# The last four units of a layernorm tail moved from VectorE to ScalarE and GpSimd

### Which function is being tuned?

```python
xn = _layernorm(x)                        # no gain, no bias
# _L0_attn_ref, after the four projections and the chunked cumsum
retrieved = (mem_real * cos(qp) + mem_imag * sin(qp)) / math.sqrt(dim)
out = einsum('bsd,ed->bse', _layernorm(retrieved, ln_g, ln_b), Wo) + bo
# _L0_ffn_ref
logits = sigmoid(einsum('bth,eh->bte', X, Wr))
topk_vals, topk_I = top_k(logits.transpose(0, 2, 1), k)    # k = 128 of 1024
...                                       # gather, qkv, rope, attention, Wo, scatter-add
x = x + _L0_attn_ref(xn, ...) + _L0_ffn_ref(xn, ...)
```

### Which lines change?

For units 60 to 63, ScalarE negates the squared mean and forms the variance with two small activations that read the PSUM column, and scales the two halves of the projection into `y_sb`. GpSimd adds the constant row to both halves in place ahead of the DMA. VectorE's variance and its two scale-and-add instructions are gone for these units. PE's waits still count `final_done`, which ScalarE now raises.

```diff
@@ scalar, step
+                def last_variance(v):
+
+                    act.wait_ge(msq_done, v + 1)
+                    nc.scalar.activation(neg_sq[:, v % 2, :], m_sq[:, v % 2, :], ACT.Copy, scale=-1.0).then_inc(neg_done, 1)
+                    act.wait_ge(neg_done, v - UNITS + 5)
+                    act.wait_ge(var_done, v)
+                    act.wait_ge(ve2_done, v - 1)
+                    for t in range(2):
+                        op = nc.scalar.activation(var2[:, v % 2, t:t + 1], out_banks(v, 0)[:, t, D + 1:D + 2], ACT.Identity,
+                                                  scale=1.0 / D, bias=neg_sq[:, v % 2, t:t + 1])
+                    op.then_inc(var_done, 1)
+
+                def last_scaling(v):
+
+                    act.wait_ge(rstd2_done, v + 1)
+                    act.wait_ge(final_done, 2 * v)
+                    act.wait_ge(y_added[v // 2 % 2], 16 * (v // 4))
+                    for t in range(2):
+                        nc.scalar.activation(y_sb[:, v // 2 % 2, 2 * (v % 2) + t, :], out_banks(v, 0)[:, t, 0:D], ACT.Copy,
+                                             scale=rstd2[:, v % 2, t:t + 1]).then_inc(final_done, 1)
...
                     mean_square()
+                    if has(s, UNITS, UNITS + 4):
+                        last_variance(s - 4)
+                    if has(s, UNITS + 1, UNITS + 5):
+                        last_scaling(s - 5)
@@ vector, step
-                has_pair, has_final, had_unit = has(s, -7, UNITS - 7), has(s, 5, UNITS + 5), has(s, 1, UNITS + 1)
+                has_pair, has_final, had_unit = has(s, -7, UNITS - 7), has(s, 5, UNITS + 1), has(s, 1, UNITS + 1)
...
                 if s is not None and s > UNITS:
-                    variance(m - 1, u - 1)
                     for r in range(2 * (s - UNITS - 1), 2 * (s - UNITS)):
                         top_round(r)
@@ gpsimd, step
+                if has(s, UNITS + 1, UNITS + 5) and s is not None:
+                    v = s - 5
+                    pool.wait_ge(final_done, 2 * v + 2)
+                    rows = y_sb[:, v // 2 % 2, 2 * (v % 2):2 * (v % 2) + 2, :]
+                    nc.gpsimd.tensor_tensor(rows, rows, const_row[:, :].unsqueeze(1).to_broadcast([P, 2, D]), ALU.add
+                                            ).then_inc(y_ready, 1)
                 if m % 2 == 0 and has(s, 6, UNITS + 6):
...
+                    if s is not None and s > UNITS + 1:
+                        pool.wait_ge(y_ready, s - UNITS)
```

More of the change, by code:

```diff
@@ L135, in build @@
         rstd2 = sb("rstd2", [P, 2, 2])
+        neg_sq = sb("neg_sq", [P, 2, 2])
         lg_sb = sb("lg_sb", [2 * E, 2, HALF])
@@ L226, in build @@
             "probt_mm", "probt_done", "av_mm", "av_done", "xp_mm", "denom_done", "scale_done", "xp_done")]
+        neg_done, y_ready = sem("neg_done"), sem("y_ready")
         block = ctx.enter_context(nc.Block())
```

### What does the profiler show before the change?

How to read it: one execution, slowest core, us unless ns; L and a number is a source line. 1 busy time by engine, 2 the same in 40 slices (tenths; PEclk the granted TensorE clock), 3 DMA queues, 4 the chain that set the end, 5 groups by cost and what they waited for, 6 DMA issues and landing times.

```text
span 1010.4 us, 17682 instructions
## 1 busy us (share of the span) xinstructions
PE 862.2 (85%) x4708; PEld 704.7 (70%) x4708; DVE 873.0 (86%) x2334; ACT 697.9 (69%) x1595; POOL 783.4 (78%) x748
## 2 busy tenths in 40 slices
PE   8899999999999999999962039999888888888881
PEld 7577777777777777777752039999777777777770
DVE  5899999999999999999989958998777777777771
ACT  6999999999999999999840016666555555555550
POOL 3588989999999999898871047888888888888885
PEclk9999999999999999999985559999999999999996
DMA  9668777787777788765552325555555555555654
GB/s 329 194 167 207 181 184 154 182 205 187 189 160 168 200 198 189 176 138 99 95 127 42 125 72 99 98 101 98 95 98 98 99 99 96 98 97 97 99 91 52
DMA packets 80747, 138.41 MB, mean 137 GB/s; under 512 B 23849, under 2 KB 61250, under 8 KB 80450
## 3 DMA queue, kind: packets, MB, share of 16 engines
q0 software_dynamic: 35840, 73.42, 43.2%
q1 hardware_dynamic: 43234, 62.94, 19.5%
q10 hardware_dynamic: 1632, 1.57, 0.5%
HBM read 69.75 MB, written 91.23 MB: 159 GB/s over the span
## 4 chain that ended last, share of the span: by engine, by line
POOL 22%; PE 13%; DVE 8%; issue 6%; ACT 2%; DMA 1%; SPq 0%; DVEq 0%; ACTq 0%; POOLq 0%
POOL out_x L1100 14%; POOL wide L1094 8%; PE kq_banks L500 5%; DVE x_sb L715 2%; DVE top L713 2%; DVE found L911 2%; PE proj_banks L516 2%; PE bank L528 1%; PE bank L533 1%; PE kq_banks L523 1%; PE bank L506 1%; PE kq_banks L379 1%; DMA wide<-xn_rows,row_ids 1%; PE bank L398 1%; PE proj_banks L415 1%
## 5 line engine op out<-in xcount | busy, mean ns | idle before, releaser
L1100 POOL DMA_INDIRECT out_x<-retr,row_ids x128 | 203.9, 1593 | 40.8 <-issue 36.9
L379 PE MATMUL kq_banks<-xn_split,w_split 128*128 128x512 f32 x768 | 194.5, 402 | 1.3 <-DVE frac L756 1.3
L1094 POOL DMA_INDIRECT wide<-xn_rows,row_ids x128 | 126.0, 984 | 80.2 <-DVE row_ids L919 41.5
L500 PE MATMUL kq_banks<-xn_split,w_split 128*128 (+1 forms) x768 | 169.1, 356 | 0.2 <-ACT sq_area L662 0.2
L379 PEld LDWEIGHTS kq_banks<-xn_split,w_split 128*128 128x128 f32 x768 | 139.6, 188 | 30.7 <-issue 2.1
L827 DVE TENSOR_TENSOR_SCAN w_nat<-bank,wide 128x1024 f32<-128x1024 bf16 x64 | 146.0, 2282 | 0.0
L415 PE MATMUL proj_banks<-wo_c,retr 128*128 128x257 f32 x496 | 135.8, 400 | 9.2 <-DVE row_area L744 9.2
L500 PEld LDWEIGHTS kq_banks<-xn_split,w_split 128*128 128x128 f32 x768 | 130.5, 192 | 0.8 <-ACT sq_area L662 0.6
L398 PE MATMUL bank<-xn_split,w_split 128*128 128x512 f32 x384 | 106.0, 411 | 19.4 <-DVE wide L799 18.7
L668 ACT ACTIVATE w_split<-kq_banks 128x256 fp32r<-128x256 f32 x128 | 49.0, 383 | 93.5 <-PE kq_banks L523 93.5
L398 PEld LDWEIGHTS bank<-xn_split,w_split 128*128 128x128 f32 x384 | 67.2, 188 | 63.4 <-DVE wide L799 51.8
(11 more groups left out here) (139 smaller groups left out, 2190.7 us busy)
## 6 DMA issues: line engine op xcount, KB each, us to landing
out_x<-row_area POOLq DMA_DIRECT2D x64, 512.0 KB, 5.7
x_sb<-in_L_attn_x SPq DMA_DIRECT2D x32, 512.0 KB, 4.4
xn_rows<-row_area SPq DMA_DIRECT2D x32, 512.0 KB, 3.3
xn_rows<-rope_rows SPq DMA_DIRECT2D x16, 384.0 KB, 9.1
row_area<-in_L_ffn_Wqkv SPq DMA_DIRECT2D x8, 384.0 KB, 6.0
wide<-xn_rows,row_ids POOLq DMA_INDIRECT x128, 3.0
out_x<-retr,row_ids POOLq DMA_INDIRECT x128
logit_rows<-lg_sb SPq DMA_DIRECT2D x64, 16.0 KB
```

The lines of the kernel that those rows point to most:

```text
L379: mm = pe.matmul(bank[:, :], w_split[:, n, c, wp, f * P:(f + 1) * P], part[:, j, c, :], start=(g + c == 0), stop=(g + c == 3))
L500: mm = pe.matmul(ps[1][:, 0:QW], xg_split[:, m % 2, xpart, c * P:(c + 1) * P], w_cur[:, row + c, wp, :], start=(g + c == 0), stop=(g + c = ...
L1094: nc.gpsimd.indirect_dma_start(out=xg[:, ahead % 16, :], out_offset=None, in_=xn_rows, in_offset=bass.IndirectOffsetOnAxis(ap=row_ids[:, a ...
L1100: nc.gpsimd.indirect_dma_start(out=out_rows, out_offset=bass.IndirectOffsetOnAxis(ap=row_ids[:, behind:behind + 1].bitcast(U32), axis=0), ...
```

### How fast was the old version?

| what | value |
|---|---|
| median of 3 runs | 1013.4 us (1011.76 to 1014.72) |
| the profiled execution's own time | 1012.1 us |
| its span in the profile | 1010.4 us |
| VectorE busy over the span | 873.0 us (86%) |
| PE busy over the span | 862.2 us (85%) |
| ScalarE busy over the span | 697.9 us (69%) |
| GpSimd busy over the span | 783.4 us (78%) |
| 521 to 552 us: VectorE, ScalarE, GpSimd, PE busy | 29.71, 1.63, 11.57, 12.13 us |
| 552 to 572 us: VectorE, ScalarE, GpSimd, PE busy | 19.48, 0, 0, 0 us |

### What was predicted before the run?

VectorE alone was taken to set the pace from 521 to about 590 us. 1013.4 us before, less 3.5 us of removed VectorE work, gave 1009.9 us, with a range of 1008.0 to 1012.0 us.

### Did it help?

Run time stayed within half a per cent, down by 0.44%.

Over six runs of each kernel the change takes 1008.36 us (1007.21 to 1008.7) against 1012.31 us (1011.51 to 1014.72) before, 3.95 us less between the medians. The ratio over all runs is 0.9956 with a 95% interval of 0.9943 to 0.9969; it is not the quotient of the two medians, which is 0.9961. The profiled execution took 1007.21 us, with a span of 1005.5 us.

What follows compares the result with a forecast made beforehand.

Steps and rivals of the forecast that it cites:

- The place of the limit: From 521 to about 590 us VectorE alone sets the pace; work leaving it there brings the expert part forward as much.
- the other engines are nearly idle: In VectorE's stretch from 521 to about 590 us, engines other than VectorE were said to have almost no work.
- The price of the removed work: Top-k stretch on VectorE: 24.08 us less eight rounds of 2.57 us (20.56 us) gives 3.5 us, gaps included.
- the expert part should run as before: Behind the first gather: the expert part was to be unchanged, only starting 3.5 us earlier.
- the sum: Whole kernel: 1013.4 us before, less 3.5 us of work removed from VectorE, gives 1009.9 us.
- the first term of the sum: Whole kernel before the change, taken as 1013.4 us, with runs that spread over 3 us.
- the forecast gain: Whole kernel: 3.5 us, or 0.35%, with chance 0.62 for faster by over 0.3%.
- the neighbours cost VectorE nothing: Top-k stretch: no price for VectorE from its neighbours; a maximum beside a 1.62 us GpSimd addition took 1.22 us.
- The feared loss of 5.2 us: Top-k stretch: four GpSimd additions hold up VectorE 1.3 us each, giving 1015.1 us; chance of slower 0.03.

### Why the prediction came out where it did

**The main cause.** The change is faster because eight scale-and-adds and four variances leave VectorE in the one stretch where VectorE alone is on the path. From the copy of the gate key, behind which the top-k rounds start, to the last sum of row numbers VectorE took 66.37 us before and 62.96 us in both profiles of the change, 3.41 us less. The medians fell by 3.95 us in one set of runs (1012.31 to 1008.36) and by 3.56 us in another (1012.58 to 1009.02). With the change whole but two stand-in scale-and-adds put behind each two of the first eight rounds on VectorE, the kernel took 1012.11 us against 1012.43 before, a ratio of 0.9999: the gain was gone, though the tail still ran on ScalarE and GpSimd. In that kernel VectorE's stretch was 0.47 us longer than before the change and the median 0.32 us lower, so up to about 1 us from the moved tail itself is not excluded.

**The place of the limit was read right.** The prediction said that VectorE alone sets the pace from 521 to about 590 us, because GpSimd's first gather had waited 41.53 us for VectorE's addresses. After the change it still waited 41.44 us, and began 2.77 us earlier in spite of a start of the rounds that was 0.63 us later in that execution. Its remark that the other engines are nearly idle holds from 552 us on; from 521 to 552 us PE was busy 12.13 us and GpSimd 11.57 us, but from the start of the rounds on VectorE did not wait for them.

**The price of the removed work was 0.09 us too large.** The prediction took the removed work as 24.08 us less eight rounds of 2.57 us, 3.5 us. One pair of rows gives 2.57; over eight rounds without anything between them it is 20.67 / 8 = 2.584 us, and the removed work 3.41 us. With the variance alone moved the stretch shrank by 0.27 us, with the scaling and the addition alone by 3.13 us, and the two make up the whole.

**The step that failed: "the expert part should run as before".** The prediction put every change behind the first gather at nothing. In the profiled execution the part behind that gather took 416.27 us instead of 418.40, 2.13 us less, on top of the 3.41 us of the removed work. The 2.13 us have three parts. First, the rows of the first gather landed after 3.12 us instead of 3.49, and the first group of expert matmuls began 0.38 us sooner. This comes again: in all six profiles of kernels with moved work the gather took 3.06 to 3.12 us, and in the two without 3.49 and 3.62 us. In the two, one packet of the DMA queue that carries instructions moved 1 to 2 us after the gather's start, and in the six none did. That this packet costs the 0.4 us is likely but was not tested, and by the end of the single profiles other scatter covers it. Second, TensorE's granted clock was back at 2.4 GHz some 8 us after the first gather instead of some 11 us, which made 1.17 us by the third group of matmuls. Third, 0.58 us came later in the part, in small steps whose cause stays open.

The second and the third part do not come again. The second profile of the change had the clock back after 10.6 us and took 419.16 us, and the six other kernels took 418.35 to 419.33 us, so the sum should not hold them. Against its own repeat the early clock put the first result of the experts out 1.1 us sooner (18.00 us after the first gather instead of 19.10), and the other 1.8 us of the difference arose behind it. What the sum lacked besides is the scatter of the start: ScalarE's first tanh began anywhere from 16.87 to 17.95 us in the profiles. The Trainium skill (TensorE: Matmul & The Clock Gate, What's actually happening) calls the number of slow matmuls at the start run-variable for one and the same kernel. By that rule, carried over to a start in the middle of a kernel, the early rise belongs to the execution and not to the change, and the two profiles of the change agree.

**The time itself.** 1009.9 us were forecast and 1008.36 us measured. Of the 1.5 us between them 1.1 is the first term of the sum, the kernel before: it stood at 1013.4 us over three runs and at 1012.31 over six. The rest is the gain, 3.95 us instead of 3.5. The second set has 3.56 us between its medians, but its ratio, 0.9953, is if anything lower than the first set's 0.9956, and ratios of that size are 4.5 to 4.8 us. So the runs do not tell 3.5 from 4.5 us. Both intervals of the ratio (0.9943 to 0.9969 and 0.9936 to 0.997) hold the 0.9966 that 3.41 of 1012.3 us come to. That the forecast gain lies so near the measured one is in part luck, as neither the gather nor the scatter was in the sum.

**The forecast that the neighbours cost VectorE nothing held, for a narrower reason than it gave.** It took one maximum of 1.22 us beside a GpSimd addition as proof for VectorE's work as such. That holds for what is left on VectorE here: the maximum and the replacement, with one large operand in SBUF, took 1.23 and 1.21 us beside the new additions. It does not hold for every instruction. When stand-in scale-and-adds were put on VectorE, with both large operands in SBUF, the two pairs of them that began well within an addition took 1.25 and 1.21 us instead of 0.88. The scale-and-adds of the kernel before, with one large operand in PSUM, were not held up: the pair that began at 517.65, while a GpSimd operation of the same size ran from 517.12 to 518.39, took 0.87 us. The Trainium skill (SBUF — State Buffer, Who interferes with whom) has the rule for both: a VectorE instruction with at most one SBUF input, outside the two-port modes, does not contend with GpSimd, while one with two SBUF inputs contends with a GpSimd instruction that reads SBUF. By that rule only the second kind can be held up by an addition, and the trace agrees: a pair that began 0.57 us before an addition's end lost 0.37 us, one that began 0.53 us before it lost 0.33 us, and one that began 0.11 us before it lost nothing. The feared loss of 5.2 us, four times the whole length of an addition, was seen nowhere; a shorter hold-up is real, but this change leaves no instruction of that kind on VectorE beside an addition.

**What stays open.** With the variance alone moved the median was 1.2 us lower than before (1011.21 against 1012.43), where VectorE's stretch gives 0.27. Declaring the change's tile and semaphores without using them left the time at 1012.59 us against 1012.58, so the place of things in memory does not explain it. The same holds, less strongly, for the others: taking VectorE's stretch off the kernel before, the medians of all kernels with moved work lie 0.15 to 0.95 us below that sum. The sooner landing of the first gather has the sign and the size for this, but no run varied it alone. Eight matmuls on PE ahead of the experts did not bring the clock back sooner (10.6 us after the first gather), and the kernel with them took 1008.11 us; what a clock at 2.4 GHz from the first expert on is worth was not measured.

### What carries over to other kernels?

Where one engine alone carries the path between two parts and the others wait for it, price a move off it by the distance between the starts of the same instructions with and without the moved work between them, averaged over several repeats, and ask of each neighbour only whether it ends in time. To prove such a gain, put stand-in work of the same length back on the engine: if the gain goes, it was the occupation. A difference of two spans is not the size of an effect of 0.3%; add up the parts, and take a part into the account only when a second profile of the same kernel shows it. Look at the part that should run as before too: here its first transfer was 0.4 us shorter in every kernel with moved work.

### What did the runs show of the hardware that was not expected?

- A VectorE scale-and-add of 128x256 f32 with both large operands in SBUF took 0.86 us at the longest and had a median of 0.48 us over eight; the longest one ran beside a GpSimd addition of 1.27 us. The same instruction with one operand in PSUM took 0.47 to 0.48 us in all ten cases near the end of the attention part of the kernel before, one of them wholly within a GpSimd operation of 1.27 us.
- 3.62 us of matmuls, followed by 1.16 us of waiting, left PE at 1.2 GHz for another 8 us or so; the granted clock came back no earlier, counted from the first gather, than in the repeat of the change without them (a mean of 0.85 against 0.84 in the stretch from 10 to 12 us after it).
- The stretch of 66 us on VectorE repeats to 0.01 us between two profiles of different executions: 62.96 and 62.96 us for the change, 66.37 and 66.37 us for the kernel before and the one that only declares the change's tile and semaphores, which have the same instructions. The start of the kernel scatters by 1 us, and the expert part by 1 us in seven of the eight profiles and by 3 us with the eighth.
- The rows of the experts' first gather, the same instruction in all eight kernels, landed after 3.49 and 3.62 us where a packet of the instruction queue moved 1 to 2 us after the gather's start, and after 3.06 to 3.12 us in the six kernels where none did.
